# Expert table comparisons on VectorE, sixteen buffers for gathered rows, and a later head mask

**Profiler page.** The page is one execution under the profiler, slowest core; times in us unless marked ns, Lnnn a source line. Parts: engine busy times, 40 slices in busy tenths (PEclk is TensorE's granted clock), DMA queues, the critical chain, the costliest instruction groups (busy, mean ns, idle before and its releaser), DMA issues.

```text
span 1067.7 us, 29420 instructions
## 1 busy us (share of the span) xinstructions
PE 909.7 (85%) x10110; PEld 799.1 (75%) x10111; DVE 609.7 (57%) x1082; ACT 629.3 (59%) x1442; POOL 361.2 (34%) x475
## 2 busy tenths in 40 slices
PE   2788787887878764669899999999999999999982
PEld 2767676776766643558788888888888888888872
DVE  4799999999888748256442332323232332324655
ACT  2788888888878735236555545454555545454530
POOL 6134343343433223991221212112121212006775
PEclk9899999999999857789999999999999999999996
DMA  2243433333222124224521111111111111114765
GB/s 80 75 129 106 130 117 113 128 104 95 76 64 70 51 76 122 72 70 158 179 70 51 46 53 42 54 42 49 49 49 49 46 52 44 47 31 137 206 188 161
DMA packets 78915, 92.88 MB, mean 87 GB/s; under 512 B 9656, under 2 KB 72000, under 8 KB 78848
## 3 DMA queue, kind: packets, MB, share of 16 engines
q1 hardware_dynamic: 70240, 72.26, 21.4%
q0 software_dynamic: 6816, 18.62, 6.4%
q10 hardware_dynamic: 1792, 1.09, 0.4%
HBM read 62.84 MB, written 29.10 MB: 86 GB/s over the span
## 4 chain that ended last, share of the span: by engine, by line
PE 47%; POOL 9%; DVE 2%; DMA 2%; issue 2%; ACT 0%; SPq 0%; DVEq 0%; POOLq 0%
PE ps L91 15%; PE ps L92 15%; PE ps L93 15%; POOL yg L942 5%; POOL yg L917 4%; PE ps L1213 2%; DMA yg<-ydisp,pos_all 1%; DVE og L1088 1%; DMA og<-x_dram 1%; DMA out<-og 0%; DVE a_l L1115 0%; PE ps L1226 0%; DVE og L1144 0%; DMA ydisp<-og 0%; ACT a_h L977 0%
## 5 line engine op out<-in xcount | busy, mean ns | idle before, releaser
L967 ACT ACTIVATE a<-ps,b_sb 128x256 f32<-128x256 f32 x312 | 130.6, 470 | 171.4 <-PE ps L93 171.4
L1115 DVE TENSOR_TENSOR a_l<-a,a_h 128x2048 f16<-128x2048 f32 x55 | 126.2, 2294 | 121.4 <-ACT a_h L977 121.3
L91 PE MATMUL ps<-xbt_h,w_h 128*128 128x256 f16 x624 | 171.1, 274 | 3.9 <-DVE xbt_l L1170 3.9
L92 PE MATMUL ps<-xbt_l,w_h 128*128 128x256 f16 x624 | 171.0, 274 | 0.0
L93 PE MATMUL ps<-xbt_h,w_l 128*128 128x256 f16 x624 | 171.0, 274 | 0.0
L92 PE MATMUL ps<-w_l,a_h 128*128 x624 | 170.2, 273 | 0.0
L91 PE MATMUL ps<-w_h,a_h 128*128 x624 | 170.2, 273 | 0.0
L93 PE MATMUL ps<-w_h,a_l 128*128 x624 | 170.2, 273 | 0.0
L400 ACT ACTIVATE w_h<-ps,mx 128x128 f32<-128x128 f32 x512 | 143.7, 394 | 17.5 <-DVE mx L481 16.6
L1170 DVE TENSOR_TENSOR xbt_l<-ps,xbt_h 128x512 f16<-128x512 f32 x39 | 26.9, 691 | 204.2 <-ACT xbt_h L973 204.2
L586 PE MATMUL ps<-ident,w_h 128*128 128x128 f32 x512 | 88.7, 300 | 37.0 <-ACT w_h L400 36.9
(11 more groups left out here) (199 smaller groups left out, 2564.4 us busy)
## 6 DMA issues: line engine op xcount, KB each, us to landing
ydisp<-og SPq DMA_DIRECT2D x39, 256.0 KB, 2.1
stage<-in_w SPq DMA_DIRECT2D x16, 512.0 KB, 4.0
b_sb<-in_w SPq DMA_DIRECT2D x16, 512.0 KB, 4.8
og<-x_dram SPq DMA_DIRECT2D x48, 128.0 KB
xs<-in_x SPq DMA_DIRECT2D x32, 128.0 KB, 2.0
cs<-in_ctx SPq DMA_DIRECT2D x32, 128.0 KB, 2.1
xr<-in_x SPq DMA_DIRECT2D x32, 128.0 KB, 2.2
x_dram<-x SPq DMA_DIRECT2D x32, 128.0 KB, 2.0
```

The costliest lines, as they stand in the source:

```text
L91: eng.matmul(out, stationary[0], moving[0], start=start, stop=False)
L92: eng.matmul(out, stationary[0], moving[1], start=False, stop=False)
L967: ins = act.activation(a32[:, f * R:(f + 1) * R], h_ps(f), ACT.Silu, scale=1 / WSCALE, bias=b1_sb[:, bass.ds(own_e * FB + f, 1)] if is_exp ...
L1115: dve.tensor_tensor(a[par][1][:], a32[:], a[par][0][:], ALU.subtract).then_inc(a_ready, 1)
```

**Timings so far.**

| what | before |
|---|---|
| device time, median of 3 | 1068.98 us |
| profiled execution: device time, span | 1069.48 us, 1067.7 us |
| busy in the span: TensorE, VectorE, ScalarE, GpSimd | 909.7, 609.7, 629.3, 361.2 us |
| granted TensorE clock, 413 to 437.6 / 437.6 to 451 / 451 to 484 / 484 to 526 us | 0.59, 0.86, 0.84, 1.00 |
| TensorE busy in the same four stretches | 1.11, 13.40, 23.52, 38.15 us |
| the 64 gathers of routed rows on GpSimd (L942): busy, mean of one | 72.9 us, 1139 ns |
| first of these gathers starts | 966.64 us |
| GpSimd's waits between these gathers: for the next issue / for a free buffer | 18.3 us in 60 / 1.9 us in 3 |
| first transposes of TensorE begin | 15.48 us |
| first product of the first block on TensorE | 399.14 to 406.66 us, of the second from 406.88 us |
| high half of block 0 on ScalarE (L977) | 408.31 us, 1.91 us long |

**Computes.**

```python
# x, ctx: (32, 128, 256); 16 heads of 16; 8 experts of 1024, the best 2 per token
x = x + tanh(g_x) * attention(layernorm(x), ctx, ctx)        # w_q, w_k, w_v, w_o and biases
h = layernorm(x)
probs = softmax(h @ Wg); vals, idx = top_k(probs, 2)
cw = scatter(vals / (sum(vals) + 1e-9))
y  = einsum(cw, silu(h @ W1[e] + b1[e]) @ W2[e] + b2[e])     # the chosen experts
y += 0.1 * (silu(h @ Ws1 + bs1) @ Ws2 + bs2)                 # the shared expert
x  = x + tanh(g_f) * y
```

**Change tried.** Four things change. The 64 `on_slot` comparisons go from GpSimd to VectorE, each batch of eight behind its `on_lane` comparison. In step 0 VectorE makes the low half of block 0 between the counts and the positions (`place` is split into `place` and `positions`). TensorE's token products go behind the second product of the block before, in the same steps. In the back part each of the 16 units has its own buffer for gathered rows and for the residual, in the expert weights' memory, and residuals are loaded ahead in pairs. At the start, the head mask is built after GpSimd's first norm, with a semaphore of its own that ScalarE waits for.

```diff
+            pool.wait_ge(const_self, 12)
             pool.engine_nop().then_inc(const_ready, 1)
+            def head_masks():       # the 16 affine_selects that stood ahead of const_ready
...
+                pool.engine_nop().then_inc(masks_ready, 1)
             def step(t, par, more):
+                if isinstance(t, int) and t == FIRST + 1:
+                    head_masks()
...
+                    if isinstance(t, int) and t == FIRST + 1:
+                        act.wait_ge(masks_ready, 1)      # ahead of km_h
...
+        og_all = w1_hl[0][:].bitcast(F32).rearrange("p (u i d) -> p u i d", u=NG, i=GB)
+        yg_all = [w[:].bitcast(F32).rearrange("p (u n d) -> p u n d", u=NG // 2, n=GB * TOPK) for w in w2_hl]
...
 # sync, step BACK and after
+                    sp.wait_ge(h_mm, FB // 2 * BACK)
                     for i in range(2):
-                        sp.wait_ge(y_stored[i], 16 * ((NSTEP + 1 - i) // 2))
-                    load_back(0)
-                    load_back(1)
+                        sp.wait_ge(og_stored[i], 16 * GB * NFRONT // 2)
+                    for i in range(2):
+                        load_pair(i)
...
+                    if i + 2 < NBACK:
+                        load_pair(i + 2)
...
 # gpsimd
-            pool.wait_ge(place_ready, 1)
-            for n in range(NT // BATCH):
-                wait(pool, pair_mm, n - 1)
-                for i in range(BATCH):
-                    c = n * BATCH + i
-                    ins = pool.tensor_scalar(on_slot[n % 2][:, i, :], slot_no[:], slot[:, c:c + 1],
-                                             token_no[:, c // TOPK:c // TOPK + 1], ALU.is_equal, ALU.mult)
-                ins.then_inc(slot_ready, 1)
...
             for u in range(2 * NBACK):
-                wait(pool, yg_used, u - 1)
                 for k in range(n):
                     pool.indirect_dma_start(
-                        out=yg[u % 2][:, k, :], ...).then_inc(y_gathered[u % 2], 16)
+                        out=yg_of(u)[:, k, :], ...).then_inc(unit_gathered[u], 16)
 # vector, lanes(n), behind on_lane
+                for i in range(BATCH):
+                    c = n * BATCH + i
+                    ins = dve.tensor_scalar(on_slot[n % 2][:, i, :], slot_no[:], slot[:, c:c + 1],
+                                            token_no[:, c // TOPK:c // TOPK + 1], ALU.is_equal, ALU.mult)
+                ins.then_inc(slot_ready, 1)
 # vector, step 0
                     choose()
                     place()
+                    dve.wait_ge(a_hi, 1)
+                    dve.tensor_tensor(a[0][1][:], a32[:], a[0][0][:], ALU.subtract).then_inc(a_ready, 1)
+                    positions()
...
 # tensor, step j: the block moves from ahead of the second product of block j - 1 to behind it
-                if isinstance(j, int) and 1 <= j <= NT // BATCH // 2:
-                    for n in (2 * j - 2, 2 * j - 1):
-                        ...
                 b = j - 1
                 if live(b, NBLK):
...
                     ins.then_inc(y_mm, 1)
+                if isinstance(j, int) and 1 <= j <= NT // BATCH // 2:
+                    for n in (2 * j - 2, 2 * j - 1):
+                        ...
```

More of the change, by code:

```diff
@@ L234, in attention @@
         w_staged, w_split = sems("w_staged"), sems("w_split")
-        names = ("const_self bias_loaded attn_w_hi w_hi prep_self attn_w_ready ln1_self ln1_stats pool1_self xn_ready acts_mm "
+        names = ("const_self masks_ready bias_loaded attn_w_hi w_hi prep_self attn_w_ready ln1_self ln1_stats pool1_self xn_ready acts_mm "
                  "acts_hi acts_ready qk_mm v_mm q_hi qk_ready v_hi v_ready s_mm smax p_ready pt_mm pt_hi "
@@ L238, in attention @@
                  "xn2_ready xnt_mm xnt_hi xnt_ready lr_mm lr_ready")
-        (const_self, bias_loaded, attn_w_hi, w_hi, prep_self, attn_w_ready, ln1_self, ln1_stats, pool1_self, xn_ready, acts_mm,
+        (const_self, masks_ready, bias_loaded, attn_w_hi, w_hi, prep_self, attn_w_ready, ln1_self, ln1_stats, pool1_self, xn_ready, acts_mm,
          acts_hi, acts_ready, qk_mm, v_mm, q_hi, qk_ready, v_hi, v_ready, s_mm, smax, p_ready, pt_mm, pt_hi,
@@ L332, in _ @@
                                pattern=[[1, P]], channel_multiplier=-1).then_inc(const_self, 1)
[L334 to L346, removed]
-            pool.engine_nop().then_inc(const_ready, 1)
+            pool.wait_ge(const_self, 12)
+            pool.engine_nop().then_inc(const_ready, 1)
+            def head_masks():
+                for i in range(2):
+                    for g in range(GRP):
+                        lo = DH * (2 * g + i)
+                        col = headmask[:, i:i + 1]
+                        n = 12 + 2 * (i * GRP + g)
+                        pool.wait_ge(const_self, n)
+                        pool.affine_select(out=col, in_=col, compare_op=ALU.is_gt, fill=1.0, base=lo,
+                                           pattern=[[0, 1]], channel_multiplier=-1).then_inc(const_self, 1)
+                        pool.wait_ge(const_self, n + 1)
+                        pool.affine_select(out=col, in_=col, compare_op=ALU.is_gt, fill=0.0, base=lo + DH,
+                                           pattern=[[0, 1]], channel_multiplier=-1).then_inc(const_self, 1)
+                pool.wait_ge(const_self, 12 + 4 * GRP)
+                pool.engine_nop().then_inc(masks_ready, 1)
             def rstd(b, par, mv, var, rs, self_sem):
@@ L746, in experts, with og_of, yg_of @@
         stage = [b2_sb[:, i * F:(i + 1) * F] for i in range(2)]
+        og_all = w1_hl[0][:].bitcast(F32).rearrange("p (u i d) -> p u i d", u=NG, i=GB)
+        yg_all = [w[:].bitcast(F32).rearrange("p (u n d) -> p u n d", u=NG // 2, n=GB * TOPK) for w in w2_hl]
+        pair_loaded = [sem(f"pair_loaded{i}") for i in range(NBACK)]
+        unit_gathered = [sem(f"unit_gathered{i}") for i in range(NG)]
+        def og_of(u):
+            return og_all[:, u]
+        def yg_of(u):
+            return yg_all[u // (NG // 2)][:, u % (NG // 2)]
         def work(i):
@@ L767, in experts @@
         names = ("table_self logit_shifted prob_ready mask_ready rank_mm table_ready place_ready rows_ready pool_const "
-                 "lane_ready slot_ready pair_mm token_ready xbt_mm xbt_hi xbt_ready h_mm h_used a_hi a_ready y_mm y_used late_hi og_self pair_ready yg_used")
+                 "lane_ready slot_ready pair_mm token_ready xbt_mm xbt_hi xbt_ready h_mm h_used a_hi a_ready y_mm y_used late_hi og_self pair_ready")
         (table_self, logit_shifted, prob_ready, mask_ready, rank_mm, table_ready, place_ready, rows_ready, pool_const,
-         lane_ready, slot_ready, pair_mm, token_ready, xbt_mm, xbt_hi, xbt_ready, h_mm, h_used, a_hi, a_ready, y_mm, y_used, late_hi, og_self, pair_ready, yg_used,) = (
+         lane_ready, slot_ready, pair_mm, token_ready, xbt_mm, xbt_hi, xbt_ready, h_mm, h_used, a_hi, a_ready, y_mm, y_used, late_hi, og_self, pair_ready) = (
             sem(n) for n in names.split())
-        og_loaded, og_stored, y_stored, xb_loaded, y_gathered, w_staged, w_split = (
-            sems(n) for n in ("og_loaded", "og_stored", "y_stored", "xb_loaded", "y_gathered", "w_staged_b", "w_split_b"))
+        og_loaded, og_stored, y_stored, xb_loaded, w_staged, w_split = (
+            sems(n) for n in ("og_loaded", "og_stored", "y_stored", "xb_loaded", "w_staged_b", "w_split_b"))
         tokens_used = sem("tokens_used")
@@ L818, in load_og, with store_og @@
                                  v["x2_dram"][(g * GB + i) * P:(g * GB + i + 1) * P, :]).then_inc(og_loaded[par], 16)
-            def store_og(unit, g, rows):
+            def store_og(unit, g, rows, tile):
                 for i in range(GB):
                     sp.dma_start(rows[(g * GB + i) * P:(g * GB + i + 1) * P, :],
-                                 og[unit % 2][:, i, :]).then_inc(og_stored[unit % 2], 16)
+                                 tile[:, i, :]).then_inc(og_stored[unit % 2], 16)
             def step(j, par, inner):
@@ L839, in step @@
                     sp.wait_ge(y_used, b + 1)
-                    store_og(b, b, v["x2_dram"])
+                    store_og(b, b, v["x2_dram"], og[b % 2][:])
                 if is_front(j + 1):
@@ L855, in step @@
                 if isinstance(j, int) and j == BACK:
+                    sp.wait_ge(h_mm, FB // 2 * BACK)
                     for i in range(2):
-                        sp.wait_ge(y_stored[i], 16 * ((NSTEP + 1 - i) // 2))
-                    load_back(0)
-                    load_back(1)
+                        sp.wait_ge(og_stored[i], 16 * GB * NFRONT // 2)
+                    for i in range(2):
+                        load_pair(i)
                 b = j - 1
                 if is_back(b):
-                    u = 2 * (b - BACK)
-                    sp.wait_ge(pair_ready, b - BACK + 1)
-                    store_og(u, b - BACK, v["out_rows"])
+                    i, u = b - BACK, 2 * (b - BACK)
+                    if i + 2 < NBACK:
```

(45 more changed lines are left out.)

**Outcome.** The kernel now needs 2.8% less time.

The kernel after takes 1039.05 us, the median of four runs (1036.3 to 1039.75), against 1069.04 us, the median of four runs of the kernel before (1065.96 to 1072.01). The ratio is 0.9718, with a 95% interval of 0.97 to 0.9736. The profiled execution took 1038.8 us, with a span of 1037.0 us.

The account below looks back on a forecast made before the run. The prediction took GpSimd's comparisons to set the front's pace, with TensorE idling behind them. Savings of 26 us (front), 3 (start) and 1.5 (end) sum to 30.5 us, giving 1038.5 us, range 1031 to 1046.

Parts of the forecast that it names:

- GpSimd sets the pace in the front: Front part: GpSimd's 32 comparisons take 32.05 us, and TensorE, whose products wait in order behind them, idles 33.7 us.
- The price of a comparison on VectorE: Front steps: 78 elements cost about the 0.20 us of a 64-element operation; a batch some 1.2 us plus 1.2 us for lanes.
- The sum of the front: Front part, from comparisons on VectorE and the earlier low half of block 0: 26 us saved, a little clock loss counted.
- Idle time of TensorE in step 1: Front step 1: about 8 us idle, waiting for positions, a weight half and two batches; close to nothing in steps 2 to 4.
- The wait for the first routed block stays 3.9 us: TensorE's wait between the front and the routed blocks: 3.9 us, unchanged.
- The start: Head mask behind the first norm: first transposes about 3.5 us earlier, mask ready just in time, 3 us saved.
- The end: Gathers bound by GpSimd's own issue, 1139 ns and 0.30 us each, not by buffers; early residuals save a last wait, 1.5 us.
- The way to a slower kernel: Front: comparisons cost VectorE about 1.0 us, its steps grow past 20 us, TensorE waits on; 1075 us; slower given 0.015.

**Why the prediction was right, and where a term was off.**

The main cause of the measured 30 us is that 64 small comparisons left GpSimd, on whose pace TensorE stood waiting beside the front blocks. With the comparisons alone on VectorE the kernel took 1054.8 us against 1069.9, 15.1 us less, half of the gain. With the new order alone (the early low half of block 0, and the token products behind the second product) and the comparisons still on GpSimd it took 1064.7 us, 5.2 us less; with both 1044.9 us, 24.5 us less than 1069.4 measured beside it. That is four fifths of the gain. The stretch from the first product of the second part to the low half of the first routed block went from 125.8 us to 109.4, 120.1 and 100.2 us in these three kernels, and to 100.3 us in the kernel after.

**GpSimd sets the pace in the front: right.** TensorE's waits on comparisons were 33.7 us before, 8.8 after. The prediction took the mean of 1.0 us for a comparison there. The trace has more in it: the median is 0.627 us and the longest 4.73 us. Timeline of GpSimd and of VectorE, kernel before, around 418 us:
```profile
417.70 4.51 POOL L917 TENSOR_SCALAR yg<-slot_no,slot,token_no 128x78 f16<-128x78 f32 x1
```
```profile
419.52 2.35 DVE L1119 SCALAR_TENSOR_TENSOR w_l<-b_sb,w_h 128x1024 f16<-128x1024 f32 x2
```
One comparison began just after VectorE had begun its low half (417.21 us, 2.38 us long), and it ended at 422.21, when the two weight halves behind that were done (421.87). At the median, 64 would take 40.1 us; they were busy 62.8 us. So about 22.7 us of GpSimd's time went into a few stretched comparisons, all of them beside VectorE's operations with two inputs, and the move took away both the slower engine and that. No run separates the two. The Trainium skill, "SBUF — State Buffer", section "Who interferes with whom", says that a VectorE instruction with two SBUF inputs contends with a GpSimd instruction that reads SBUF; its section "Summary: rules for kernel authors" says that the second one to issue is blocked until the first finishes. This trace agrees that it is held, 4.51 us beside 0.627, and shows it held over three VectorE instructions in a row.

**The price of a comparison on VectorE: the term that was mis-sized.** The prediction put a batch at 1.2 us of comparisons and 1.2 us of lanes, from a 0.20 us operation of 64 elements. The comparison of 78 elements takes 0.32 us and one starts each 0.23 us, so eight take 1.85 us of VectorE's time. A VectorE step was therefore 11.83 us, not the 10.85 of the prediction's own terms. TensorE's step was as forecast, about 11 us. Its token products in steps 2 to 4, timeline of TensorE in the kernel after, 436.9 to 460.6 us:
```profile
436.93 0.75 PE L1251 MATMUL ps<-yg 128*128 128x78 f16 x16
...
448.00 0.75 PE L1251 MATMUL ps<-yg 128*128 128x78 f16 x16
...
459.06 0.46 PE L1251 MATMUL ps<-yg 128*128 128x78 f16 x8
460.10 0.45 PE L1251 MATMUL ps<-yg 128*128 128x78 f16 x8 [0.58 <-DVE yg L1066]
```
They follow each other at 11.07 us without a wait; only in step 4 have VectorE's longer steps caught up with TensorE, for 0.58 us. With every comparison made twice the kernel took 1053.1 us, 14.1 us more than after, and the front stretch grew by 13.7 us for 64 x 0.231 = 14.8 us of work: more time on VectorE is on the path almost in full, so the margin between the two engines was about 1 us.

**The sum of the front: nearly right, in part by luck.** 26 us were forecast and the front stretch is 25.5 us shorter. Two sizes were off and nearly cancel. Windows of this stretch, kernel before and kernel after (columns: length, then busy us and instructions of TensorE, its weight loads, VectorE, ScalarE, GpSimd, then granted clock, DMA share, GB/s; the granted clock of a stretch is a mean over its two levels, 0.50 and 1.00):
```profile
399.14:524.90 125.76, 89.04 (x790) 76.64 (x790) 74.00 (x111) 59.65 (x91) 73.21 (x79) 0.85 0.37 117
```
```profile
395.89:496.15 100.26, 86.44 (x790) 75.33 (x790) 88.51 (x175) 59.49 (x91) 9.14 (x15) 0.94 0.46 147
```
TensorE's idle time fell from 36.7 to 13.8 us, 22.9 less, where the forecast waits gave 33.7 - 8 = 25.7. Its busy time for the same 790 products fell by 2.6 us, where the sum of 26 left 0.3 us for the clock. The forecast named some 5 us as lost to the clock before and did not say how much of it would come back. From 437.6 to 484 us the granted clock was 0.86 and then 0.84 before and 1.00 after; from 413 to 437.6 us it was still 0.86 after.

**Idle time of TensorE in step 1: nearly right.** About 8 us were forecast; the trace has 6.0 and 2.3 us on the first two batches, and 1.3 us on the early low half ahead of them, 9.6 us in all. Close to nothing was forecast for steps 2 to 4, and the trace has 0.6 us.

**The wait for the first routed block stays 3.9 us: a little wrong.** It became 4.5 us, and behind it the granted clock was lower for longer. Windows of the kernel after, of the kernel before, and of the kernel with both front parts alone, each from the start of the first routed block's low half; columns as above.
```profile
496.15:501.15 5.00, 4.18 (x20) 3.00 (x21) 0.69 (x2) 0.84 (x2) 0.00 (x0) 0.50 0.52 162
501.15:506.15 5.00, 5.00 (x40) 4.17 (x38) 0.00 (x0) 2.08 (x5) 0.18 (x1) 0.82 0.33 103
```
```profile
524.90:529.90 5.00, 4.18 (x25) 3.14 (x26) 0.69 (x2) 0.84 (x2) 0.00 (x0) 0.68 0.51 160
529.90:534.90 5.00, 5.00 (x46) 4.49 (x45) 0.69 (x1) 3.27 (x8) 1.15 (x2) 0.98 0.32 106
```
```profile
498.18:503.18 5.00, 4.19 (x27) 3.25 (x28) 0.68 (x2) 0.84 (x2) 0.00 (x0) 0.66 0.51 161
503.18:508.18 5.00, 5.00 (x49) 4.53 (x47) 0.69 (x1) 3.65 (x8) 1.39 (x3) 1.00 0.34 105
```
TensorE has 60 products in these ten microseconds of the kernel after, not the 71 of the kernel before; at 0.11 us from one to the next that is 1.2 of the 1.4 us by which the routed stretch grew. The longer wait is not shown to be the reason. With both front parts alone the wait was 4.4 us, and yet the clock was 0.66 and 1.00, with 76 products, and the routed stretch took 441.4 us. With every comparison made twice the wait was 3.9 us, the clock 0.50 and 0.90, and that stretch took 442.7 us. Why the clock was lower in this execution stays open. A faster front also meets its next limit, the loads of the late weights. ScalarE's waits, kernel before and kernel after, 415 to 525 us:
```profile
ACT w_h L981 <- DMA b_sb<-in_w: 4.1, 8, 1.4
```
```profile
ACT w_h L985 <- DMA b_sb<-in_w: 23.5, 14, 5.7
```
From 460 to 500 us they are 10.9 us in the kernel after. That they are what made the wait for the first routed block 0.6 us longer is inferred from the order of events; no run took them away alone.

**The start: right.** 3 us were forecast. The first norm starts at 9.09 us instead of 13.13 and the first transposes at 11.43 us instead of 15.48, 4.05 us earlier where 3.5 were forecast. The lead survives the 32 attention steps, and with the mask moved alone the kernel took 1067.0 us, 2.9 us less than 1069.9 measured beside it.

**The end: right in kind, short in size.** GpSimd's own issue of the gathers bounds the stretch: the median gather takes 946 ns before and after, with a pause of 0.30 us behind each. The 1139 ns that the prediction took as the price of a gather is a mean, with the stretched ones in it. 1.5 us were forecast. With the sixteen units alone the kernel took 1067.7 us, 2.2 us less, and its trace has 2.5 us; in the kernel after it is 3.3 us. The parts read from the traces are 1.0 us of buffer waits, 1.4 us less of stretched gathers (72.9 to 71.5 us busy) and 0.8 us behind the last gather. The 1.4 us cannot be put down to the buffers: the 64 gathers were busy for 70.9 to 73.6 us in five traces with two buffers and for 71.5 to 72.5 us in three with sixteen units. So the size of this gain is known only roughly.

**The way to a slower kernel** (comparisons that cost VectorE the 1.0 us they cost GpSimd, 1075 us) did not occur, as they cost 0.23 us there.

**What to carry to other kernels.**

Where one engine waits in order for small operations of GpSimd, look at the minimum and the maximum of one operation and not at the mean: a median of 0.63 us beside a maximum of 4.7 us says that something holds it up now and then, and here every stretched comparison stood beside VectorE's long operations. Price the moved operation by its own form (the spacing of a run of them, with its scalar operands) and add it to every other operation of the new engine's step: that sum, 11.83 us here, is the step of the new engine, and the longer of the two engines' steps sets the pace (TensorE's was 11.07 us). When a wait ahead of a stage cannot be removed, put into it a product whose inputs are ready; here that was worth 5.2 us alone and 9.4 us (24.5 less 15.1; 9.2 us in the traces' front stretch) once the batches were quick.

**What the runs showed of the hardware that was not expected.**

A gather issued by GpSimd is stretched beside VectorE's low half. Timelines of GpSimd and VectorE in the kernel after, 955 to 959 us:
```profile
955.22 0.94 POOL L946 DMA_INDIRECT w_h<-ydisp,pos_all  x1 [0.30 <-issue]
956.46 2.21 POOL L946 DMA_INDIRECT w_h<-ydisp,pos_all  x1 [0.30 <-issue]
```
```profile
955.57 2.28 DVE L1129 TENSOR_TENSOR a_l<-a,a_h 128x2048 f16<-128x2048 f32 x1
```
The second gather takes 2.21 us instead of 0.94 and ends 0.8 us after the low half (957.85). VectorE makes seven low halves while the gathers run. Seven of the 64 gathers take 1.89 us or more in the kernel after, and each begins 0.3 to 1.3 us after a low half starts. The traces of all eight kernels have seven such gathers, one for each low half. No run moved a low half away from a gather, so that the one causes the other is read from this coincidence. The Trainium skill, "SBUF — State Buffer", section "Who interferes with whom", tells of a probe in which `tensor_tensor` did not stall a DMA, and infers as the reason that it takes only the read interface, while descriptor generation needs the write interface; this trace differs for gathers, and the measurement decides.
